# Two up blocks and half a down matrix issued before the hold for the gathers, gate rows stored in eight transfers

## The edit

SyncE issues the last two up blocks of group 1 ahead of the hold, then waits for all stores to `xf_dram` and issues the first half of expert 4's down matrix, also ahead of the hold; the second half follows behind it. The gate rows are stored in eight transfers in place of twelve. The last round of unread products during the search has 5 in place of 7.

```diff
-XF_STORES = 16 * (2 + 12)
+XF_STORES = 16 * (2 + 8)
...
             sp.wait_ge(base_stored, 32)
             sp.wait_ge(rows_full, ROW["moe_t"] + 12)
+            load_up(1, 2)
+            load_up(1, 3)
+            sp.wait_ge(xf_stored, XF_STORES)
+            load_down_half(4, 0)
             for p in range(2):
                 sp.wait_ge(gathered[p], 16)
-            load_down(4)
-            load_up(1, 2)
-            load_up(1, 3)
+            load_down_half(4, 1)
...
             for q in range(4):
-                for i in range(3):
-                    first = GATE_AT[q] + GATE_PIECE * i
-                    n = min(GATE_PIECE, GATE_AT[q + 1] - first)
-                    act.dma_start(xf_dram[first:first + n, D:D + EXPERTS], lg[0:n, 4 * i + q]).then_inc(xf_stored, 16)
+                first, last = GATE_AT[q], GATE_AT[q] + 2 * GATE_PIECE
+                n = GATE_AT[q + 1] - last
+                act.dma_start(xf_dram[first:last, D:D + EXPERTS].rearrange("(i p) e -> p i e", p=GATE_PIECE),
+                              lg[:, q:q + 5:4]).then_inc(xf_stored, 16)
+                act.dma_start(xf_dram[last:last + n, D:D + EXPERTS], lg[0:n, 8 + q]).then_inc(xf_stored, 16)
...
-            for r, n in enumerate((11, 7, 10, 7)):
+            for r, n in enumerate((11, 7, 10, 5)):
```

## What the kernel has to compute

```python
def _L1_ffn_ref(x, W_router, b_router, W_up, b_up, W_down, b_down):
    ...
    k = min(int(bs * C_CAP) // E, bs)
    xf = x.reshape(bs, H)
    h = xf @ W_router + b_router
    Sm = jax.nn.softmax(h, axis=-1)
    G_ek, idx_ek = jax.lax.top_k(Sm.T, k)
    tokens = xf[idx_ek]
    D_FF = W_up.shape[-1]
    tok_g = tokens.reshape(NUM_GROUPS, GROUP_SIZE, k, H)
    up = jnp.einsum('gjkh,ghf->gjkf', tok_g, W_up) + b_up[:, None, None, :]
    act = jax.nn.silu(up).reshape(E, k, D_FF)
    Eout = jnp.einsum('ekf,efh->ekh', act, W_down) + b_down[:, None, :]
    weighted = G_ek[..., None] * Eout
    y = jnp.zeros((bs, H), dtype=x.dtype).at[idx_ek.reshape(-1)].add(weighted.reshape(-1, H))
```

## The kernel as it stood

| | before |
|---|---|
| median of 3 runs | 1542.72 us (1539.61 to 1544.13) |
| the profiled execution | 1544.76 us, span 1542.6 us |
| TensorE busy | 1438.5 us, 93% of the span |
| DMA queue of SyncE (q1) | 171.87 MB |
| HBM read and written | 153.62 MB and 21.82 MB |
| chain that ended last | TensorE 77%, DMA 8%, VectorE 6%, SyncE's queue 3% |

### Profiler output for the unedited kernel

One profiled execution on the slowest core, in us unless ns is written; L12 is line 12 of the kernel. 1 busy time (PEld: TensorE's weight loads), 2 busy tenths in 40 slices (PEclk: granted clock), 3 DMA queues, 4 the chain that ended last, 5 costly groups with the idle time before them and its releaser, 6 DMA issues.

```text
span 1542.6 us, 18856 instructions
## 1 busy us (share of the span) xinstructions
PE 1438.5 (93%) x7210; PEld 963.8 (62%) x7210; DVE 656.5 (43%) x1282; ACT 400.0 (26%) x667; POOL 437.8 (28%) x446
## 2 busy tenths in 40 slices
PE   4999998999999899999999989999999699999996
PEld 2545865544777687666666635778867485555562
DVE  6522136789655424566666240624251541111110
ACT  2310014221502432544444324101151401000010
POOL 2300003002110310788888728002010112222111
PEclk9999998999999799999999999999999999999998
DMA  8000010023000230211110091002000979999995
GB/s 272 25 0 0 1 57 1 4 102 105 25 1 7 83 108 4 58 26 42 26 26 9 8 211 49 0 24 114 1 0 24 384 265 398 381 390 397 412 411 194
DMA packets 45188, 179.22 MB, mean 116 GB/s; under 512 B 7484, under 2 KB 8070, under 8 KB 43179
## 3 DMA queue, kind: packets, MB, share of 16 engines
q1 hardware_dynamic: 40141, 171.87, 31.1%
q0 software_dynamic: 3248, 5.64, 1.7%
q10 hardware_dynamic: 1711, 0.51, 0.2%
HBM read 153.62 MB, written 21.82 MB: 114 GB/s over the span
## 4 chain that ended last, share of the span: by engine, by line
PE 77%; DMA 8%; DVE 6%; SPq 3%; ACT 2%; issue 1%; POOL 1%; POOLq 0%; DVEq 0%; ACTq 0%
PE psum L1195 8%; PE psum L1186 7%; PE psum L1824 7%; PE psum L1553 6%; PE psum L1217 4%; DMA arena<-in_w_down 4%; PE psum L1784 4%; PE psum L1539 3%; PE psum L1399 3%; PE psum L1644 3%; DMA arena<-in_w_in 3%; PE psum L1541 3%; SPq L471 3%; PE psum L1353 2%; PE psum L1362 2%; PE psum L1417 2%
## 5 line engine op out<-in xcount | busy, mean ns | idle before, releaser
L776 POOL TENSOR_TENSOR arena<-arena 125x420 f32<-125x420 f32 x192 | 178.6, 930 | 28.0 <-POOL arena L776 1.3
L1824 PE MATMUL psum<-arena 128*39 128x512 f32 (+1 forms) x704 | 158.7, 607 | 8.6 <-DMA arena<-in_w_down 7.7
L2183 DVE TENSOR_REDUCE neg_max<-psum 125x1 fp32r<-125x1250 f32 x80 | 116.8, 1460 | 100.9 <-PE psum L1507 53.3
L1088 ACT ACTIVATE arena<-psum 125x420 f32<-125x420 f32 x240 | 107.6, 521 | 124.5 <-PE psum L1541 124.4
L1824 PEld LDWEIGHTS psum<-arena 128*39 128x39 f32 (+1 forms) x704 | 52.3, 118 | 109.0 <-issue 98.2
L1186 PE MATMUL psum<-arena 128*128 128x512 f32 (+1 forms) x288 | 104.9, 526 | 4.4 <-DMA arena<-in_w_in 3.7
L870 POOL DMA_INDIRECT out_x<-arena,idx x32 | 44.9, 1402 | 205.9 <-DMA out_x<-arena,idx 116.9
L1553 PE MATMUL psum<-arena 125*64 125x210 f32 x960 | 102.7, 349 | 0.0
L1539 PE MATMUL psum<-arena_r 128*125 128x420 f32 x240 | 92.5, 385 | 0.7 <-ACT arena_r L1077 0.7
L1155 ACT ACTIVATE arena<-psum,vec 128x156 f32<-128x156 f32 (+1 forms) x88 | 28.2, 388 | 247.0 <-PE psum L1784 246.2
L2438 DVE TENSOR_SCALAR arena<-psum,gates 39x512 f32<-39x512 f32 x32 | 24.0, 750 | 159.8 <-PE psum L1824 159.3
(11 more groups left out here) (430 smaller groups left out, 2509.9 us busy)
## 6 DMA issues: line engine op xcount, KB each, us to landing
arena<-in_w_down SPq DMA_DIRECT2D x96, 768.0 KB, 17.5
arena<-in_w_down SPq DMA_DIRECT2D x32, 512.0 KB, 20.0
arena<-in_w_up SPq DMA_DIRECT2D x23, 682.5 KB, 18.1
up_extra<-in_w_up SPq DMA_DIRECT2D x9, 682.5 KB, 19.6
adj<-a_spill SPq DMA_DIRECT2D x1, 5468.8 KB
bc<-k_dram SPq DMA_DIRECT2D x16, 312.5 KB, 4.2
gw<-in_gw SPq DMA_DIRECT2D x2, 2048.0 KB, 9.1
arena<-in_wkqv SPq DMA_DIRECT2D x1, 3072.0 KB, 18.8
```

Of the source, the lines that this page charges most:

```text
L776: pool.tensor_tensor(SUMS[rnd % 2], SUMS[rnd % 2], PT[s % P_RING], ALU.add).then_inc(sum_added, 1)
L1088: act.activation(PT[s % P_RING], ring(step_entry(s))[:, 0:QW], ACT.Exp).then_inc(ring_done, 1)
L1824: ins = pe.matmul(o[64 * j:64 * j + CAP, :], ACTT[g % 2][0:w, f, at:at + CAP], DN[e % 5][0:w, f], start=f == 0, stop=f == FT - 1)
L2183: dve.tensor_reduce(neg_max[:, k:k + 1], max_bank[:, 0:N], AX.X, ALU.max, negate=True).then_inc(max_ready, 1)
```

## A guess before measuring

TensorE was taken to set the pace until about 1380 us, then the weight stream to 1520 us. With about none of the 7.3 us lead left and group 0 about 0.5 us later, it predicted 1543 us, between 1539.5 and 1546.

## Timing with the edit

Slower: a run takes 0.6% more time than it did.

| | before | after |
|---|---|---|
| median of 4 runs | 1542.46 us (1539.61 to 1544.13) | 1551.73 us (1547.36 to 1553.58) |
| ratio | | 1.006, 95% interval 1.004 to 1.008 |
| the profiled execution | 1544.76 us, span 1542.6 us | 1547.36 us, span 1545.2 us |
| first product of the router | 1226.29 us | 1221.72 us |
| first down product | 1273.96 us | 1278.18 us |

What follows compares the result with a forecast made beforehand.

Steps and rivals of the forecast that it cites:

- The early bytes bring nothing: At the queue's waits for group 0's buffers: of the 7.3 us lead from 2.97 MB sent early, about none is left.
- The moment at which TensorE begins group 0: At the start of group 0 on TensorE: about 0.5 us later, and the gates and the end with it.
- a gain of up to 1 us: At the release of the gathers by the gate stores: fewer stores and two filler products less could bring up to 1 us.
- a loss by the half matrix: At the gathers, which had idle transfers before: they now share them with the half matrix, 3.8 us of traffic.
- a condition for a slower kernel: Ahead of group 0: slower by the bound would need gathers over 3 us late and a clock dip behind; chance 0.09.

## Review

### Why the prediction was wrong

I had forecast 1543 us, no change; the kernel took 1551.73 us, 9.3 us over before. The main cause: TensorE began the experts' first group (group 0) later and slower. Its first down product came 8.8 us later, because the gathers of its tokens started later, took twice as long, and had no slack behind them, and because TensorE's clock fell to half behind the wait.

Times below are offsets from the router's first product (x @ W_router), since the stretch ahead of it, which the change does not touch, differs by several us from one execution to the next. The release is the start of the first gather; the hold is the wait of SyncE's queue for the first two gathers; the unread products are TensorE products whose result nobody reads, put there to keep it at work.

**The early bytes bring nothing: that step held.** I had argued that the 2.97 MB sent ahead, 7.3 us of the stream, would be given back where the queue waits for TensorE to free a buffer. In the trace after, the transfers run at 112 GB/s from 1274 to 1284 us, the 10 us up to the moment at which TensorE frees the first down buffer of group 0, where before they ran at 407 GB/s (1270 to 1280 us). The giving back begins sooner than I had said: after, the queue stands for 6.85 us, and before for 0.90 us, until TensorE has read a first up block of group 0, a wait that I had not listed. From the first down product to the start of the program's last piece of work the kernel took 262.6 us before and 260.9 us after. With only the gate stores and the number of unread products changed, and so no lead at all, it took 259.9 us; with those and the two up blocks ahead, 262.7 us. So these differences do not follow the lead.

**The moment at which TensorE begins group 0: this step failed.** I had put it 0.5 us later, from a gain of up to 1 us by fewer stores and two fewer unread products, and a loss by the half matrix, which shares the transfers with the gathers. The first down product came 8.8 us later. The rest of the program came later with it: the first down buffer of group 0, for which the queue waits, came free 8.78 us later. By the profile the 8.79 us have three parts:

- The release came 2.27 us later (30.50 against 28.23 us). I had it up to 1 us earlier. With the stores and the unread products alone changed it came at 29.16 us, and the time stayed (ratio 1.0001); with the two up blocks ahead as well it came at 32.43 us, and the kernel took 1547.12 us against 1541.35 us. In four profiles with the up blocks ahead the release lies between 30.50 and 32.67 us, in four without between 28.23 and 29.48 us, whether the gate rows go out in eight stores or twelve. So it is with the up blocks ahead that the stores land later. They make the stream of weights longer just there: read in stretches of 1 us, the DMA share falls below 0.7 at 24 to 26 us with them and at 22 to 23 us without. No run had the up blocks ahead with twelve stores, so how much of the delay the form of the stores shares in is not shown.
- The first tokens came 6.82 us behind the release in place of 3.42, 3.40 us more. I had named this and gave it no size of its own; with up to 1 us set against it, my 0.5 us leave it at most 1.5 us. With the half matrix alone ahead of the hold the gather took 6.88 us, and the kernel 1547.36 us against 1541.35 us. The half matrix is issued 0.81 us ahead of the first gather, and TensorE turned its tokens at the end of 7 us in which the transfers ran at 302 GB/s (1252 to 1259 us). The Trainium skill (DMA: Bandwidth & Descriptors, "Issuing engines are not separate DMA queues") says that transfers started by different engines end up on the same 16 DMA engines and interleave there. This trace agrees: SyncE's half matrix doubled the time of GpSimd's gather.
- From the first tokens to the first up product it took 4.41 us in place of 2.79, and from there to the first down product 14.73 in place of 13.23: 3.12 us in all. My sum had nothing for this; I had it only as a condition for a slower kernel (gathers over 3 us late and a clock dip behind them), and gave slower a chance of 0.09; the first tokens came 5.67 us late, and the dip came. TensorE had waited 6.44 us, 0.85 us of it because its unread products, two fewer, ended sooner (30.88 against 31.73 us). The granted clock then was 0.50, 1.2 GHz, from 1259 to 1266 us. The Trainium skill (TensorE: Matmul & The Clock Gate, "What's actually happening") says that the clock gate is set by how busy the array has recently been, and that the throttled state is the default. The runs here agree: behind a wait of 1.40 us the clock stayed at 1.00, behind waits of 4.37 and 4.73 us it was 0.50, and with unread products put into the wait of 4.37 us it stayed at 1.00 and the first down product came 3.2 us earlier. In the three profiles with changes whose clock stayed at 1.00 the way from the first tokens to the first down product took 16.02 or 16.03 us, before 16.02 us.

The sum is 2.27 + 3.40 + 3.12 = 8.79 us. A second profile of the change gave 4.44 + 3.54 + 3.59 = 11.57 us; its runs took 1552.13 us against 1539.52 us.

The prediction read the start of the gather and its releaser, and did not ask how much slack stood behind it. The trace of before answers that: TensorE's unread products end at 1258.01 us, just where the first tokens begin, and the weight load of these tokens waited 0.33 us for the gather. The unread products cover the gather exactly. What the stores and the gather lose falls on TensorE, and the clock adds to it.

In the traces the clock's part is paid once: it is 3.64 us with the up blocks alone, 3.51 us with the half matrix alone, and 3.12 and 3.59 us in two profiles with both. The times do not settle whether the rest adds up: the up blocks (with the new stores) cost 5.8 us, the half matrix 6.0 us, and both together 9.3 us in one comparison and 12.6 us in another.

What stays open: with the whole change and the wait bridged by unread products the profiled execution kept its clock, but the kernel took 1550.17 us, no less by its interval than the change (ratios 1.0067 and 1.0071). That the clock costs some 3 us up to the first down product is shown in the traces; that these 3 us reach the time is only suggested (1543.96 us against 1539.52 us with the half matrix bridged, 1547.36 us against 1541.35 us with it unbridged).

### What to carry to other kernels

A hole in the transfers is not free time if a small transfer in it is what the busy engine waits for next: here 1.57 MB put into the hole doubled a gather of 3.4 us, and there was no slack behind it. What is sent beside small stores can delay them too: with 1.40 MB of up blocks ahead the stores that release the gathers landed 1 to 4 us later. Bytes sent early count only as far as free buffers carry them; look for the next wait of the queue on the consumer, as a lead ends there. And count what an idle wait of TensorE does to its clock: here 3.1 to 3.6 us behind waits of 4.37 to 8.77 us, and nothing behind one of 1.40 us.

### What the runs showed of the hardware that was not expected

When the gate stores had landed depended little on when the last of them, 13 KB, was issued. In the eight profiles it was issued between 15.5 and 26.0 us behind the router's first product, and the gathers were released between 28.2 and 32.7 us. So it took 14.14 us to land in one profile of the change (issue at 1237.25 us, landing at 1251.39 us) and 5.86 us in the other, where ScalarE's queue had spent 9.84 us on the issue just before it; it took 11.54 us with eight stores and the loads of before, and 9.94 us with twelve stores and the half matrix ahead. In these profiles the landing goes rather with the end of the stream of weights: the release came 4.6 to 7.4 us behind the moment at which the DMA share fell below 0.7. The last stretch of it is slow: from 1248 to 1252 us after, the transfers run at 59 GB/s with a share of 0.16, and that store was still on its way. No run here looked into why.
